# Three stages, one barrier between them: GpSimd's drain left out and the semaphores cleared a stage later

### What is the reference?

```python
def moe(x):                                   # 8 experts, top 2, one shared expert, hidden 512
    shared = (silu(x @ sw1) * (x @ sw3)) @ sw2
    top, sel = top_k(x @ router_w.T + bias, 2)
    weight = one_hot(sel, 8) * softmax(top)
    eo = silu(einsum(x, w1)) * einsum(x, w3)  # for every expert
    return einsum(weight, eo, w2) + shared

def mamba(x):
    h = rmsnorm(x, norm1_w)
    z = (h @ in_w.T) * sigmoid(h @ gate_w.T)
    dt = softplus(z @ dt_w.T + dt_b);  B, C = split(z @ x_proj_w.T)
    # along the sequence, for 512 channels x 16 states:
    state = exp(dt * A) * state + (dt * z) * B
    y = sum_over_states(state * C) + z * Dp
    x = x + y @ out_w.T
    hn = rmsnorm(x, norm2_w)
    return x + (silu(hn @ gate) * (hn @ up)) @ down

x = x + 0.5 * moe(layernorm(x))               # stage a
x = x + mamba(layernorm(x))                   # stage b
x = x + 0.5 * moe(layernorm(x))               # stage c
```

### Which lines change?

The block of each stage is opened with `no_gpsimd_drain=True`: at its end the other engines drain their pipelines as before, GpSimd does not drain its DMA queue, and the barrier is one of semaphores only. The clearing of semaphores and the second barrier behind each stage are gone. The semaphores of stage a are cleared by GpSimd at the beginning of stage b, without a barrier; those of b and c are cleared together behind stage c, with one ordinary barrier after them. As no semaphore is freed before stage b has got its own, some are merged: a stage's three small fills count up one semaphore, and chains of Exp, Ln and Exp count up one semaphore where they had two or three. The order of the arithmetic is the same.

```diff
-@contextmanager
-def phase(nc):
-    sems = []
-    def new(name):
-        sems.append(nc.alloc_semaphore(name=name))
-        return sems[-1]
-    yield new
-    nc.clear_and_free_semaphores(sems)
-    nc.all_engine_barrier()
...
 # moe
-    with phase(nc) as new, ExitStack() as ctx:
+    with ExitStack() as ctx:
...
-        block = ctx.enter_context(nc.Block())
+        block = ctx.enter_context(nc.Block(no_gpsimd_drain=True))
...
-            sp.dma_start(dst_t[TT], const[:, C_ZERO:C_ZERO + D]).then_inc(s_spare, 16)
+            sp.dma_start(dst_t[TT], const[:, C_ZERO:C_ZERO + D]).then_inc(s_zeros, 16)
             sp.wait_ge(s_filled, 1)
-            sp.dma_start(slots_p, slot_info[:, :, :]).then_inc(s_fill, 16)
+            sp.dma_start(slots_p, slot_info[:, :, :]).then_inc(s_zeros, 16)
...
-            pool.wait_ge(s_fill, 16)
+            pool.wait_ge(s_zeros, 3 * 16)
...
 # mamba
-    with phase(nc) as new, ExitStack() as ctx:
+    with ExitStack() as ctx:
...
+        nc.clear_and_free_semaphores(done)
+
-        block = ctx.enter_context(nc.Block())
+        block = ctx.enter_context(nc.Block(no_gpsimd_drain=True))
...
-                        a.activation(eF[:, :], eF[:, :], ACT.Ln, bias=1.0).then_inc(s_lnF, 1)
+                        a.activation(eF[:, :], eF[:, :], ACT.Ln, bias=1.0).then_inc(s_sigF, 1)
                     if u == AT["gate_sigmoid"][b]:
-                        act.wait_ge(s_lnF, n + 1)
+                        act.wait_ge(s_sigF, 2 * n + 1)
...
 # the kernel
+        sems = {"a": [], "b": [], "c": []}
+        def maker(stage):
+            def new(name):
+                sems[stage].append(nc.alloc_semaphore(name=name))
+                return sems[stage][-1]
+            return new
...
-        mamba(nc, x1, x2, b_rows, w, mamba_w, const, s_weights, W, x_all, L, normed_a, normed_c, moe_w[SHARED], fixed)
-        moe(nc, "c", x2, out, normed_c, slots_c, moe_w, dict(fixed, loads=[], sem=s_fixed), const, W, x_all, L, PLAN_C)
+        mamba(nc, x1, x2, b_rows, w, mamba_w, const, s_weights, W, x_all, L, normed_a, normed_c, moe_w[SHARED], fixed, new_b, sems["a"])
+        moe(nc, "c", x2, out, normed_c, slots_c, moe_w, dict(fixed, loads=[], sem=s_fixed), const, W, x_all, L, PLAN_C, new_c)
+        nc.clear_and_free_semaphores(sems["b"] + sems["c"])
+        nc.all_engine_barrier()
```

More of the change, by code:

```diff
@@ L10 @@
-from contextlib import ExitStack, contextmanager
+from contextlib import ExitStack
 from dataclasses import dataclass
@@ L100, in wait, with moe @@
         eng.wait_ge(sem, value)
-@contextmanager
-def phase(nc):
-    sems = []
-    def new(name):
-        sems.append(nc.alloc_semaphore(name=name))
-        return sems[-1]
-    yield new
-    nc.clear_and_free_semaphores(sems)
-    nc.all_engine_barrier()
-def moe(nc, tag, src, dst, normed, slots, weights, fixed, const, W, x_all, L, plan, later=()):
+def moe(nc, tag, src, dst, normed, slots, weights, fixed, const, W, x_all, L, plan, new, later=()):
     ident = const[:, C_IDENT:C_IDENT + P]
@@ L194, in moe @@
         s_filled = sem("filled")
-        s_fill = sem("fill")
-        s_spare = sem("spare")
         s_xin = [sem(f"xin{g}") for g in range(SGROUPS)]
@@ L349, in _ @@
             pool.wait_ge(s_ids, 1)
-            pool.wait_ge(s_zeros, 16)
             for q in range(2):
@@ L363, in _ @@
                     wait(pool, s_plain, 16 * (SGROUPS - plan.groups))
-                    pool.wait_ge(s_spare, 16)
                 if i >= LAG:
@@ L812, with mamba @@
 FFN_WEIGHTS = {"fg_w": [P, DC, F], "fu_w": [P, DC, F], "fd_w": [P, FB - 1, D], "fd_last": [F_LAST, D]}
-def mamba(nc, src, dst, b_rows, w, ffn, const, s_weights, W, x_all, L, normed_in, normed, shared_w, fixed):
+def mamba(nc, src, dst, b_rows, w, ffn, const, s_weights, W, x_all, L, normed_in, normed, shared_w, fixed, new, done):
     ident = const[:, C_IDENT:C_IDENT + P]
@@ L945, in mamba @@
         s_eF = sem("eF")
-        s_lnF = sem("lnF")
         s_sigF = sem("sigF")
@@ L968, in mamba @@
         s_eB = sem("eB")
-        s_lnB = sem("lnB")
         s_sigB = sem("sigB")
@@ L988, in mamba @@
         s_lu = sem("lu")
-        s_le = sem("le")
-        s_ll = sem("ll")
         s_lsig = sem("lsig")
@@ L998, in mamba @@
         s_xin = [sem(f"xin{g}") for g in range(EARLY)]
[L999 to L1002, removed]
         s_enorm = sem("enorm")
@@ L1009, in mamba @@
         s_kept = sem("kept")
-        s_L = sem("L")
-        block = ctx.enter_context(nc.Block())
+        nc.clear_and_free_semaphores(done)
+        block = ctx.enter_context(nc.Block(no_gpsimd_drain=True))
         def taken(eng, v, c):
@@ L1203, in early @@
                     if u == ET["pow"][g]:
-                        pool.wait_ge(s_eve, g + 1)
+                        pool.wait_ge(s_ve, 2 * CHUNKS + g + 1)
                         g_ = g % 2
-                        nc.gpsimd.tensor_tensor(e_rstd[:, g_, :], e_ve[:, g_, :], nhalf[:, 0, :], ALU.pow).then_inc(s_ers, 1)
+                        nc.gpsimd.tensor_tensor(e_rstd[:, g_, :], e_ve[:, g_, :], nhalf[:, 0, :], ALU.pow).then_inc(s_rstd, 1)
             for u in range(UNITS):
@@ L1324, in back @@
                         act.wait_ge(s_eB, c * FB + b + 1)
-                        a.activation(eB[0:m, :], eB[0:m, :], ACT.Ln, bias=1.0).then_inc(s_lnB, 1)
+                        a.activation(eB[0:m, :], eB[0:m, :], ACT.Ln, bias=1.0).then_inc(s_sigB, 1)
                     if u == AT["ffn_sigmoid"][b]:
-                        act.wait_ge(s_lnB, c * FB + b + 1)
+                        act.wait_ge(s_sigB, 2 * (c * FB + b) + 1)
                         a.activation(eB[0:m, :], eB[0:m, :], ACT.Exp, scale=-1.0).then_inc(s_sigB, 1)
@@ L1342, in late_silu @@
                 wait(act, s_lgu, n)
[L1343 to L1346, removed]
+                a.activation(eB[:, :], pK[0][:, :], ACT.Exp, scale=-1.0).then_inc(s_lsig, 1)
+                act.wait_ge(s_lsig, 3 * n + 1)
+                a.activation(eB[:, :], eB[:, :], ACT.Ln, bias=1.0).then_inc(s_lsig, 1)
+                act.wait_ge(s_lsig, 3 * n + 2)
                 a.activation(eB[:, :], eB[:, :], ACT.Exp, scale=-1.0).then_inc(s_lsig, 1)
@@ L1666, in front @@
                     if u == AT["z"][b]:
-                        dve.wait_ge(s_sigF, c * EB + b + 1)
+                        dve.wait_ge(s_sigF, 2 * (c * EB + b + 1))
                         dve.wait_ge(s_fullF[0], c * F_USES[0] + 2 + b)
@@ L1682, in back @@
                     if u == AT["ffn_gate"][b]:
-                        dve.wait_ge(s_sigB, n)
+                        dve.wait_ge(s_sigB, 2 * n)
                         v_.tensor_tensor(ff[0:m, b, :], eB[0:m, :], back_bank(0, b, alone)[0:m, :], ALU.mult).then_inc(s_gu, 1)
@@ L1690, in late_mult @@
             def late_mult(i, b):
-                dve.wait_ge(s_lsig, i * HC + b + 1)
+                dve.wait_ge(s_lsig, 3 * (i * HC + b + 1))
                 v_.tensor_tensor(late_h[:, b, :], eB[:, :], pK[0][:, :], ALU.mult).then_inc(s_lgu, 1)
@@ L1766, in early @@
                     if u == ET["normalise"][g]:
-                        dve.wait_ge(s_ers, g + 1)
+                        dve.wait_ge(s_rstd, CHUNKS + g + 1)
                         if g >= 5:
@@ L1774, in early @@
                     if u == ET["variance"][g]:
-                        dve.wait_ge(s_ebns, CT * (g + 1))
+                        dve.wait_ge(s_bns, CT * (CHUNKS + g + 1))
                         for t in range(CT):
-                            v_.bn_aggr(e_mv[:, e, t, :], e_stats[:, e, t, :]).then_inc(s_ebna, 1)
-                        dve.wait_ge(s_ebna, CT * (g + 1))
-                        v_.tensor_scalar(e_ve[:, e, :], e_mv[:, e, :, 1], LN_EPS, None, ALU.add).then_inc(s_eve, 1)
+                            v_.bn_aggr(e_mv[:, e, t, :], e_stats[:, e, t, :]).then_inc(s_bna, 1)
+                        dve.wait_ge(s_bna, CT * (CHUNKS + g + 1))
+                        v_.tensor_scalar(e_ve[:, e, :], e_mv[:, e, :, 1], LN_EPS, None, ALU.add).then_inc(s_ve, 1)
                     if u == ET["statistics"][g]:
@@ L1782, in early @@
                         for t in range(CT):
-                            v_.bn_stats(e_stats[:, e, t, :], x_all[:, g * CT + t, :]).then_inc(s_ebns, 1)
+                            v_.bn_stats(e_stats[:, e, t, :], x_all[:, g * CT + t, :]).then_inc(s_bns, 1)
                 if u == ET["L"]:
@@ L1787, in early @@
                     v_.tensor_tensor(L[:, 0:n, :], pF[1][:, 0:n * E].rearrange("p (t e) -> p t e", e=E),
-                                     fixed["bias"][:, :].unsqueeze(1).broadcast_to([P, n, E]), ALU.add).then_inc(s_L, 1)
+                                     fixed["bias"][:, :].unsqueeze(1).broadcast_to([P, n, E]), ALU.add)
             for u in range(UNITS):
@@ L1812, in macaron @@
         s_fixed = ctx.enter_context(nc.semaphore("fixed"))
+        sems = {"a": [], "b": [], "c": []}
[4 more added lines that the diff above has]
+            return new
```

(9 more changed lines are left out.)

### What does the profiler show before the change?

The page is one execution under the profiler, slowest core; times in us unless marked ns, Lnnn a source line. Parts: engine busy times, 40 slices in busy tenths (PEclk is TensorE's granted clock), DMA queues, the critical chain, the costliest instruction groups (busy, mean ns, idle before and its releaser), DMA issues. The chain is left out here.

```text
span 2429.1 us, 31920 instructions
## 1 busy us (share of the span) xinstructions
PE 2205.7 (91%) x8684; PEld 1339.1 (55%) x8685; DVE 1404.2 (58%) x2067; ACT 978.8 (40%) x1799; POOL 1333.1 (55%) x1122
## 2 busy tenths in 40 slices
PE   6999999998778798989889898987899999999998
PEld 3556666665344546555555556464645556666664
DVE  5212222222289999999999999999734112222222
ACT  3112212221566576766576766755331111122111
POOL 1644444443067878696879788786302714444443
PEclk9999999999889799999999999988899999999999
DMA  6342222222211111111111111111313322222222
GB/s 220 119 153 60 43 45 45 43 43 37 88 57 40 53 31 54 40 49 45 45 45 36 57 32 53 53 58 31 109 40 104 105 88 43 45 44 43 45 44 34
DMA packets 96427, 146.92 MB, mean 60 GB/s; under 512 B 13840, under 2 KB 71888, under 8 KB 93872
## 3 DMA queue, kind: packets, MB, share of 16 engines
q1 hardware_dynamic: 64880, 107.96, 13.7%
q0 software_dynamic: 31424, 37.53, 9.6%
HBM read 104.28 MB, written 41.17 MB: 60 GB/s over the span
## 5 line engine op out<-in xcount | busy, mean ns | idle before, releaser
L1183 POOL TENSOR_TENSOR W<-W,b_Bn 128x512 f32<-128x512 f32 x512 | 651.0, 1279 | 275.8 <-DVE x_all L1723 225.6
L1723 DVE TENSOR_TENSOR_SCAN x_all<-b_dA,b_state,W 128x512 f32<-128x512 f32 x512 | 647.5, 1268 | 14.9 <-ACT b_dA L1336 8.9
L1336 ACT ACTIVATE b_dA<-W,b_negA 128x512 f32<-128x512 f32 x512 | 351.8, 688 | 308.7 <-DVE x_all L1723 303.5
L1416 PE MATMUL b_pH<-const,x_all 128*128 128x128 f32 x2048 | 327.5, 286 | 136.7 <-DVE W L1733 123.7
L1416 PEld LDWEIGHTS b_pH<-const,x_all 128*128 128x128 f32 x2048 | 246.3, 146 | 322.1 <-issue 153.9
L1733 DVE SCALAR_TENSOR_TENSOR W<-b_pH,b_C,W 128x512 f32<-128x512 f32 x480 | 348.9, 727 | 14.6 <-PE b_pH L1416 12.3
L345 POOL DMA_INDIRECT x<-a_ys,a_slot_ids x71 | 112.4, 1584 | 153.7 <-DVE a_ys L739 142.1
L345 POOL DMA_INDIRECT out<-c_ys,c_slot_ids x71 | 112.3, 1582 | 153.7 <-DVE c_ys L739 142.1
L707 DVE TENSOR_TENSOR c_hs<-c_sg,c_pU 128x512 f32<-128x512 f32 x71 | 48.8, 687 | 240.0 <-PE c_pU L491 240.0
L707 DVE TENSOR_TENSOR a_hs<-a_sg,a_pU 128x512 f32<-128x512 f32 x71 | 48.8, 687 | 237.9 <-PE a_pU L491 237.9
L337 POOL DMA_INDIRECT c_xs<-normed_c,c_slot_ids x71 | 69.4, 977 | 136.7 <-PE c_pX L482 135.6
(11 more groups left out here) (325 smaller groups left out, 3584.0 us busy)
## 6 DMA issues: line engine op xcount, KB each, us to landing
b_Bn<-b_rows SPq DMA_DIRECT2D x128, 256.0 KB, 3.3
W<-moe SPq DMA_DIRECT2D x18, 1536.0 KB, 7.3
W<-x SPq DMA_DIRECT2D x16, 512.0 KB, 4.0
x_all<-x SPq DMA_DIRECT2D x15, 512.0 KB, 8.2
normed_a<-a_xnb SPq DMA_DIRECT2D x8, 512.0 KB, 2.9
out<-c_ys SPq DMA_DIRECT2D x16, 256.0 KB, 2.1
x<-W SPq DMA_DIRECT2D x7, 512.0 KB, 3.0
normed_c<-W SPq DMA_DIRECT2D x7, 512.0 KB, 2.9
```

The costliest lines, as they stand in the source:

```text
L1183: g.tensor_tensor(dB[:, u % B_BUFS, :], dtz[:, q, k, :], Bn[:, n % 2, :], ALU.mult).then_inc(s_dB, 1)
L1336: a.activation(dA[u % A_BANKS][:, :], dt[:, q, k, :], ACT.Exp, scale=negA[:, k * N + n:k * N + n + 1]).then_inc(s_dA, 1)
L1416: last = t_.transpose(bank[:, i * P:(i + 1) * P], part, ident)
L1723: v_.tensor_tensor_scan(h[:, n % H_BUFS, k, :], dA[u % A_BANKS][:, :], dB[:, u % B_BUFS, :], initial=state[:, n, k:k + 1], op0=ALU.mult, o ...
```

### How long did it take before?

| | |
|---|---|
| median of 3 runs | 2433.0 us (2429.44 to 2433.67) |
| profiled execution, its own time | 2431.12 us |
| profiled execution, span of the trace | 2429.1 us |
| TensorE (PE) busy | 2205.7 us (91%) |
| VectorE (DVE) busy | 1404.2 us (58%) |
| GpSimd (POOL) busy | 1333.1 us (55%) |
| ScalarE (ACT) busy | 978.8 us (40%) |

### What was expected?

The prediction took only the three borders, serial for all engines, to move. Savings of 4.2, about 0.7 and 0.5 to 3.6 us summed to 5.4 to 8.5 us, for a forecast of 2426.5 us, range 2422 to 2431 us.

### What happened to the run time?

Run time went down by 0.52%.

The changed kernel took 2419.1 us (median of 5 runs, 2414.26 to 2420.77) against 2431.08 us for the kernel before (median of 5 runs, 2429.44 to 2433.67). The ratio is 0.9948, with a 95% interval of 0.9936 to 0.9959.

A forecast was written before the change was run, and what follows sets the result against it.

The forecast's parts named there:

- The drain at the end: Kernel end: if the remaining ordinary barrier drains GpSimd too, only about 0.5 us goes; if not, 3.6 us.
- a to b: Border between stages a and b: the change removes the drain and about half of the 1.3 us, 4.2 us.
- b to c: Border between stages b and c: GpSimd's drain is already over, so the change saves only about 0.7 us.
- end: Border from the last scatter to the span's end: a saving of 0.5 to 3.6 us.
- Inside the stages nothing moves: Within stages: mixture follows TensorE, Mamba its scan, merged semaphores count the same events; nothing touched is on the path.
- The rival: Stage b start: GpSimd's clearing and first loads cost some 10 us against 5, ending about 2438 us; slower: chance 0.03.

### Why was the prediction wrong: the right cause, too small, and a gain inside the stages that it had not seen?

**The direction and the main cause were right.** The kernel became faster, 2419.1 against 2431.08 us (ratio 0.9948), mainly because GpSimd's drain is gone from two borders that stop every engine. A border is counted here from the start of the last scatter, or of stage b's last VectorE instruction, to the next stage's first DMA issue or to the end of the trace. Behind stage a it was 8.94 us before the change and 4.05 us after it; with the drain put back alone it was 8.06 us, and with the drain alone taken out of the kernel before 4.93 us. That is 4.0 us for the drain from either side. At the end of the kernel it is the same, 9.58 against 5.52 us and 8.96 against 4.95 us. Between stages b and c, where GpSimd had been idle for 45 us, putting the drain back changed nothing (0.66 against 0.73 us). So the drain is worth 8.0 us of the 9.3 that the three borders lost. The timed runs agree: on one chip, where the kernel before took 2431.51 us and the changed one 2416.40 us, it took 2427.67 us with the drain put back alone, and the kernel before took 2420.61 us with the drain alone taken out. Each way that is some 11 us: the 8.0 us of the borders and about 3 us from inside the stages.

**Where the forecast's error lies.** The forecast, 2426.5 us, took 6.5 us off a median of three runs, 2433.0 us. Five runs of the same kernel gave 2431.08 us, which is 1.9 of the 7.4 us that the forecast was too high. The borders gave 2.8 us more than those 6.5 us, and 2.7 us came from inside the stages, where the prediction had nothing.

**The drain at the end was left open.** The prediction left it open whether the one ordinary barrier that stays behind the last stage drains GpSimd too, and took 0.5 to 3.6 us for that border. It does not: the border lost 3.44 us, 4.0 for the drain less 0.6 for the rest of the change, probably because the semaphores of two stages are now cleared there together. That is near the upper bound of the term.

**The drain and the second barrier were each taken too small.** The prediction divided the 4.9 us that follow the last scatter's landing into 1.3 us of barriers and clearing and 3.6 us of drain, and let the change save the drain and half of the 1.3. Measured, the drain is 4.0 us, and clearing with second barrier 0.9 to 1.0 us: 8.94 - 8.06 behind stage a, 1.73 - 0.73 behind stage b. The terms a to b, b to c and end were 4.2, 0.7 and 0.5 to 3.6 us, and were 4.89, 1.00 and 3.44 us in the traces: 9.3 instead of 5.4 to 8.5.

**"Inside the stages nothing moves" was the step that failed outright.** The prediction held that nothing which the change touches is on the path inside the stages. The stretches there, the span without the three borders, take 2409.5 and 2410.4 us in two traces of the kernel before, and 2404.0 to 2407.6 us in six traces of kernels with some of the change. The timed runs say that this is not only scatter: the borders' 9.3 us alone would make a ratio of 0.9962, and the changed kernel's two comparisons gave 0.9948 (0.9936 to 0.9959) and 0.9942 (0.9928 to 0.9955). In the first two traces the difference is 2.5 us: stage b is 1.2 us and stage c 1.8 us shorter, stage a 0.5 us longer. What moved is TensorE's clock, at two places.

The first place is stage b. TensorE begins the stage at the lower level, 1.2 GHz, after 18.22 us of waiting before and 12.85 us after, and comes to 2.4 GHz earlier in the changed kernel. Here is the kernel before and then the changed one, from the stage's first DMA issue to the rise of the clock, and the 3 us behind it. Columns: window, length, busy us (and count) of PE, PEld (weight loads), DVE, ACT and POOL, granted clock (third from the end), DMA share, GB/s:

```profile
609.98:622.48 12.50, 5.34 (x19) 4.30 (x20) 2.19 (x11) 6.27 (x14) 2.27 (x5) 0.50 0.92 335
622.48:625.48 3.00, 3.00 (x12) 1.51 (x11) 0.00 (x0) 0.93 (x2) 0.00 (x0) 1.00 0.34 84
```

```profile
605.61:616.89 11.28, 4.39 (x18) 3.88 (x19) 2.19 (x11) 5.32 (x12) 2.27 (x5) 0.50 0.91 328
616.89:619.89 3.00, 3.00 (x9) 1.28 (x8) 0.00 (x0) 1.87 (x4) 0.00 (x0) 1.00 0.51 189
```

The Trainium skill, "TensorE: Matmul & The Clock Gate", section "What's actually happening", says that the throttled state is the default and that activity releases it; the rows of 0.50 agree.

In all eight traces stage b's last VectorE instruction starts 1194.5 to 1194.6 us after this rise, while the rise comes 10.07 to 12.74 us after the stage's first DMA issue. So the stage's length follows the rise: 12.50 us and 1207.03 us before, 11.28 us and 1205.85 us after, 10.07 us and 1204.65 us in the changed kernel's second trace. Only a part of this is gained at once: the fifth group of matmuls starts 7.84 us after the first before, and 7.36 us in the changed kernel. That the clock's rise causes the rest is argued from these sums; no run set it apart.

The second place is the first expert tile of stage c. It ran at a granted clock of 0.72 over 6 us before, and at 1.00 after, which is 1.7 us in where the tile's matmuls end (from its first transposes to the next tile's, 6.33 against 4.63 us).

**What decides on either stays open.** The dip in stage c was there in all three traces of kernels with the old set of semaphores (the kernel before twice, and with the drain alone taken out) and in none of five with the merged set: the changed kernel twice, with the drain back, with an additional barrier between b and c, and with both. The drain is thus ruled out. The length of the border between b and c is not: it was 1.73 to 1.80 us in the three and 0.66 to 1.08 us in the five, so that it parts them as well as the semaphores do; the additional barrier was meant to bring it back to about 1.7 us and did not. The traces have a sign for the border. Here is the clock's last rise in stage b and the fall in the tile for the kernel before, then the same rise for the changed one:

```profile
1757.12:1759.12 2.00, 2.00 (x10) 1.84 (x10) 0.84 (x7) 1.87 (x4) 1.01 (x1) 0.50 0.50 167
1759.12:1761.12 2.00, 2.00 (x15) 1.27 (x14) 2.00 (x7) 1.75 (x3) 0.00 (x0) 1.00 0.05 17
1992.52:1994.64 2.12, 1.43 (x5) 0.72 (x6) 0.42 (x1) 0.00 (x0) 0.94 (x1) 1.00 0.35 124
1994.64:1996.64 2.00, 2.00 (x4) 0.89 (x3) 0.00 (x0) 0.18 (x1) 0.00 (x0) 0.50 0.23 66
```

```profile
1751.53:1753.53 2.00, 2.00 (x10) 1.78 (x10) 0.84 (x7) 1.90 (x5) 1.01 (x1) 0.50 0.50 173
1753.53:1755.53 2.00, 2.00 (x15) 1.30 (x14) 2.00 (x8) 1.75 (x3) 0.00 (x0) 1.00 0.03 11
```

Stage b's last VectorE instruction starts 57.9 us after that rise in all eight traces (1817.01 - 1759.12 before, 1811.46 - 1753.53 after), so that the border alone sets where stage c stands against the clock's changes: its first DMA issue comes 59.6 to 59.8 us after the rise with the dip, 58.6 to 58.9 us without. In all three traces with the dip the clock falls 235.5 us after that rise (1994.64 - 1759.12 before). A kernel with the merged semaphores and a border of 1.7 us, or one with the merging alone, would part the two; neither was run. Nor does the program alone set the clock: its mean over an execution, 0.967 in the two traces of the kernel before and 0.970 to 0.972 in the other six, was 0.970 or 0.971 in five of 24 more runs of the kernel before (2427.74 to 2430.2 us, against 2429.54 to 2433.45 us for the others).

The dip does not explain the whole of stage c either. From the sixth expert tile to the last, stage c took 385.1 us in five traces and 383.9 us in three, the changed kernel's two traces falling on both sides (385.13 and 383.90 us). No row says why.

**The rival did not happen.** Stage b was to be held up by GpSimd's clearing or by its loads hard behind the last scatter. GpSimd started 0.6 us behind the other engines in stage b, still waited 5.4 us for VectorE ahead of its first needed result, and the stage took 1205.85 us against 1207.03.

On whether the drain is needed: the Trainium skill, "DMA: Bandwidth & Descriptors", section "Two DMAs through the same engine are not ordered", says that once a DMA's completion semaphore has its full increment the data has landed. GpSimd's program here waits for that of its last scatter before the stage ends; by the trace the 4.0 us of the drain come on top of that wait, and what passes in them no row shows.

### What carries over to other kernels?

Look at a stage border as a stretch with its own sum: from the last instruction that the border must wait for to the first of the next stage, and what of that the wait for data explains. Here 3.84 us of landing explained nearly all of a 4.05 us border, so the 4.9 us above it were overhead; a border where GpSimd has long been idle (1.73 us) priced the barriers and the clearing without the drain. If GpSimd waits for the semaphores of its own DMAs anyway, leave its drain out behind fresh indirect DMAs first (4.0 us each here), then move the clearing (0.9 to 1.0 us with its barrier), and where the drain lies behind idle time expect nothing from leaving it out. Then measure the stages too: here they became shorter by 2.5 us and more along with the borders, by TensorE's clock for the larger part, which a sum over the borders alone does not hold.

### What did the hardware show unexpectedly?

- GpSimd's drain costs 4.0 us when a scatter has only just landed and nothing measurable 45 us after its last instruction; an ordinary all-engine barrier, which stays at the end of the kernel, costs 0.35 us where it was added alone (1.08 against 0.73 us).
- TensorE's granted clock fell to 0.72 over one 6 us tile in three of eight traces, each time at the same tile, with the same work before it (stage c's first tile comes 173.8 us after its first DMA issue with the dip and without). Some 1.7 us of the kernel's time hang on something that no wait in the profile names; the set of semaphores and the length of the border ahead of the stage both fit.
- A stage of 1205 us kept its end at a fixed distance from the changes of TensorE's clock: 1194.5 to 1194.6 us after the first rise and 57.9 us after the last one in all eight traces, although its first DMA issue lay 10.07 to 12.74 us ahead of the first rise.
- The inside of the stages of one and the same kernel differed by 3.0 us between two traces (2407.0 and 2404.0 us), more than the 1.9 us that the change saved behind stages a and b by moving the clearing and its barrier.
